# Decayed-neighbour layer: weight matrix applied after the aggregation instead of before it

## The chip, the cores and the metric

One core of a Trainium2 chip runs the kernel. The metric is the device time of one execution in microseconds (us), lower is better. TensorE (PE) multiplies, VectorE (DVE), ScalarE (ACT) and GpSimd (POOL) do the rest, and the queue of SyncE (SP) starts nearly all transfers.

## What is computed

The reference, cut to what matters (x is 4096 x 64, adj is 4096 x 4096 float32 with one entry in about a thousand set, weight is 64 x 64):

```python
h = jnp.maximum(_layernorm(x, axis=-1), 0.0)
support = h @ weight
mask = (adj != 0).astype(support.dtype)
rank = jnp.cumsum(mask, axis=1)
deg = rank[:, -1:]
k = jnp.minimum(deg, 100.0)
pos = rank - (deg - k)
w = mask * jnp.where(pos > 0, 0.5 ** (k - pos), 0.0)
x = x + (w @ support + bias)
```

So each neighbour counts with a power of one half: the last neighbour of a row with 1, the one before it with 1/2, and so on.

## The kernel before

**Tiling.** The 4096 rows of adj are four supers of 1024 rows (8 tiles of 128). The columns are cut from the right into 32 blocks of 127 and a tail of 32, so a super has 33 steps. Within a block 127 partitions hold columns and partition 0 holds a carry, the count of neighbours seen so far. Two streams run beside each other: stream 0 does supers 0 and 2, stream 1 does supers 1 and 3 two steps behind (`DELAY = 2`). `ENTRIES` lists the 132 steps (stream, step) in the order in which every engine goes through them, numbered i; k is the step of stream 0 at that point.

**One entry.** PE transposes eight 128 x 128 pieces of adj into `tr_ps` (L612). DVE turns them into a 0/1 mask, `mask_t` (L448). PE multiplies the mask by a matrix of counts into `cnt_ps`, in two halves g = 0, 1 of 512 columns (L629). ACT takes the exponential of each half into `wts` (L380, `encode`). DVE reads row 0 of `wts` back into row 0 of the stream's next mask, the carry (L466; L462 in two halves where a stream runs alone). PE multiplies `wts` by the support rows `sp` of the block (L644, `products`) and accumulates in `acc_ps`. The next count of the same stream needs the carry, so there is a loop exponential, carry, count, exponential through three engines, once in two entries. `LAGS`, `FROM`, `FLUSH` and `DEFER` say which products stand behind which entry (the lists `MADE` and `LAST`), `NEAR` from when on masks are made two steps ahead, `SLOTS` how many `wts` buffers a stream has.

**Making the support rows.** x is loaded once, as `x_sb`, 8 rows to a partition (256 KB for a super; L259, L368). There are four sets e of eight blocks. For each, DVE sums and centres (L471, L493), ACT squares (L387), DVE sums the squares (L475), POOL raises to the power -1/2 and scales (`scale`, L310 to L319), PE transposes (L574), ACT rectifies into `h_t` (L398), DVE copies the 32 columns that two sets share (L499), PE multiplies by the weights (L587, L590), ACT and DVE split the product into a high and a low part, `sp` (L405 and L481), which keeps precision in the fast float32 format. Written lists (`SUM_AT`, `SQUARE_AT`, `SQUARES_AT`, `TURN_AT`, `RECTIFY_AT`, `OVERLAP_AT`, `MULTIPLY_AT`, `HIGH_AT`, `LOW_AT`) place each step behind an entry: DVE's by i, those of ACT and PE by 2i + g. The first set's sums stand ahead of the first mask on DVE (L535 to L539). `FILL` and `WARM_UPS` are matmuls with no use for the result (L566, L666).

**End of a super.** ACT copies `acc_ps` out (L420; DVE L523 for the last), PE transposes it back (`turn`, L653), DVE adds its high and its low half to `x_sb`, to which POOL has added the bias, in two instructions for each group (L517, L519), and the super is stored. The first products of the stream's next super wait for these adds (L640). `FLUSH` brings stream 0's last products forward at the very end.

**Transfers.** adj is loaded in 32 chunks of four blocks, four buffers in all, two for a stream. The first four chunks come in nine pieces, each with a semaphore `fine_landed`, with x between them. Chunk i is issued when the last entry of chunk i - 4 has been transposed (L283); a store waits in the same queue (L254).

Of the kernel before, what the change touches and what calls it, by code (L numbers as in the profile page):

```python
# [7 lines left out]
P = 128  # L8
MAX_NEIGH = 100
EPS = 1e-5  # L10


def decayed_neighbour_layer(nc, x, adj, weight, bias, out):

# [38 lines left out]
    NEAR = (7, 4)  # L53
    LAGS = (1, 7)
    FROM = (4, 7)
    FLUSH = 3
    DEFER = 1
    SLOTS = (6, 9)
    SETS = SUPERS
    LB = BLOCKS // SETS  # L60
    WARM_UPS = 9
    FILL = (3, 4, 4, 4, 0, 0, 0, 0)


    SUM_AT = (None, 0, 1, 4)
    SQUARE_AT = (None, 3, 5, 13)
    SQUARES_AT = (None, 0, 2, 6)
    TURN_AT = (2, 11, 14, 23)
    RECTIFY_AT = (2, 11, 13, 23)
    OVERLAP_AT = (None, 4, 6, 8)  # L70
    MULTIPLY_AT = (2, 13, 16, 26)
    HIGH_AT = (5, 16, 19, 29)
    LOW_AT = (3, 8, 12, 14)
# [4 lines left out]
    assert TAIL == 32 and LB == 8 and SETS == 4  # L78
# [17 lines left out]
    with ctx:  # L96
# [8 lines left out]
        mask_tail = sb("mask_tail", [P, BR], BF16)  # L105
# [3 lines left out]
        xc = sb("xc", [P, 3, TILES, D], F32)  # L109
        scratch = sb("scratch", [P, 2, GR], F32)  # L110
        h_t = sb("h_t", [2 * D, 2, ROWS + TAIL], F32)
        stat = sb("stat", [P, 4, SETS, TILES], F32)
        power = sb("power", [P, TILES], F32)
        w_raw = sb("w_raw", [2 * D, D], F32)
        w_sb = sb("w_sb", [2 * D, D], F32)
        bias_sb = sb("bias_sb", [P, D], F32)
        ident = sb("ident", [P, P], F32)
# [5 lines left out]
        no_carry = sb("no_carry", [P, 1], F32)  # L123
# [6 lines left out]
        ht_zeroed = sem("ht_zeroed")  # L130
# [3 lines left out]
        fine_landed = [sem(f"fine_landed{i}") for i in range(2 * BUFS + 1)]  # L134
# [7 lines left out]
        ident_ready = sem("ident_ready")  # L142
        offset_ready = sem("offset_ready")
        no_carry_ready = sem("no_carry_ready")
        warm_ready = sem("warm_ready")
        cnt_tail_ready = sem("cnt_tail_ready")
        w_ready = sem("w_ready")
        x_summed = sem("x_summed")
        centred = [sem(f"centred{e}") for e in range(SETS)]
# [3 lines left out]
        scaled = [sem(f"scaled{e}") for e in range(SETS)]  # L153
        x_transposed = sem("x_transposed")
        ht_ready = sem("ht_ready")
        overlap_ready = sem("overlap_ready")
        sup_product = sem("sup_product")
# [9 lines left out]
        turned = [[sem(f"turned{st}{g}") for g in range(2)] for st in range(2)]  # L167
        x_biased = sem("x_biased")
        high_added = [[sem(f"high_added{st}{g}") for g in range(2)] for st in range(2)]
# [45 lines left out]
        def copy_of(st, g):  # L215

            return xc[:, g].rearrange("p t d -> p (t d)") if st else scratch[:, g]

        def first_block(e):
            return BLOCKS - (e + 1) * LB + 1  # L220

# [17 lines left out]
        def _(sp_):  # L239
# [21 lines left out]


            columns(0, 0, 1).then_inc(fine_landed[8], 16)
            columns(0, 1, 2).then_inc(fine_landed[0], 16)
            load_x(2)
            columns(1, 0, 2).then_inc(fine_landed[2], 16)
            columns(0, 2, 4).then_inc(fine_landed[1], 16)
            load_x(1)
            columns(1, 2, 4).then_inc(fine_landed[3], 16)
            load_x(0)  # L270
            sp_.dma_start(bias_sb[:], bias.rearrange("(a d) -> a d", a=1).broadcast_to([P, D])).then_inc(bias_landed, 16)
            columns(2, 4, 6).then_inc(fine_landed[4], 16)
            columns(3, 4, 6).then_inc(fine_landed[6], 16)
            columns(2, 6, 8).then_inc(fine_landed[5], 16)
            columns(3, 6, 8).then_inc(fine_landed[7], 16)
            stored = []
            for i in range(BUFS, len(CHUNK_ORDER)):
                free = last_entry(*CHUNK_ORDER[i - BUFS])
                for row, at in LAST.items():
                    if at + 4 <= free and row not in stored:  # L280
                        store(*row)
                        stored.append(row)
                sp_.wait_ge(tr_done, PLACES[free] + 1)  # L283
                c = CHUNK_ORDER[i][2]
                columns(i, c * CB, (c + 1) * CB).then_inc(adj_landed[i % BUFS], 16)
            for row in LAST:
# [10 lines left out]
        def _(pool):  # L297
# [12 lines left out]
            def scale(e, tiles):  # L310

                pool.wait_ge(sq_summed, e + 1)
                pool.tensor_scalar(stat[:, 2, e], stat[:, 2, e], D * EPS, None, ALU.add).then_inc(root_ready, 1)
                pool.wait_ge(root_ready, 2 * e + 1)
                pool.tensor_tensor(stat[:, 3, e], stat[:, 2, e], power[:], ALU.pow).then_inc(root_ready, 1)  # L315
                pool.wait_ge(root_ready, 2 * e + 2)
                for t in range(0, TILES, tiles):
                    at = xc[:, e % 3, t:t + tiles]
                    pool.tensor_tensor(at, at, per_row(stat[:, 3, e, t:t + tiles], D), ALU.mult).then_inc(scaled[e], 1)  # L319
# [417 lines left out]
```

## Time and profile before

| what | value |
|---|---|
| median of 3 runs | 223.17 us (222.1 to 224.16) |
| the profiled execution, its own time | 222.56 us |
| its span, first to last instruction | 220.8 us |
| PE busy | 204.2 us (92%) |
| ACT busy | 190.8 us (86%) |
| DVE busy | 189.8 us (86%) |
| POOL busy | 28.9 us (13%) |
| moved by DMA | 69.68 MB, mean 316 GB/s |
| mean granted TensorE clock | 0.991 |

Matmuls are pipelined, so a busy PE is not a PE at its peak. Busy shares are means over a start, a long steady stretch with two ends of supers in it, and an end. The durations of neighbouring instructions on DVE and ACT overlap by some hundredths of a microsecond, so a queue of them advances by a little less than the sum.

### The profile page before, as it was taken

The page shows a single profiled execution, that of the slowest core. Times are in us where ns is not written, and L with a number is a line of the kernel's source. Part 1 is how long each engine was busy: PE and PEld are TensorE (multiplying, and loading weights), DVE is VectorE, ACT ScalarE, POOL GpSimd, SP SyncE. Part 2 cuts the span into 40 slices and gives each one's busy share as a digit, 9 for nine tenths or more (in the row PEclk, how much of TensorE's full clock was granted, in tenths as well). Part 3 has the DMA queues.
Part 4 walks back from the last instruction along what each step waited for, and adds up shares of the span by engine and source line. Part 5 has one row for each costly group of instructions (what it writes and reads, how often), then busy time and mean ns, then how long its engine had stood idle before and what let it go on. Part 6 is the DMA issues. An engine that isn't in the chain of part 4 may idle for free.

```text
span 220.8 us, 4502 instructions
## 1 busy us (share of the span) xinstructions
PE 204.2 (92%) x1691; PEld 141.6 (64%) x1722; DVE 189.8 (86%) x307; ACT 190.8 (86%) x289; POOL 28.9 (13%) x64
## 2 busy tenths in 40 slices
PE   7669888889999999999998999989999999999993
PEld 2346677766666666666665666666666666666662
DVE  7667968789999999999988799889999999999655
ACT  2446878879999999999998799969999999999860
POOL 5625648920000000000000000000000000000000
PEclk9988999999999999999999999999999999999999
DMA  6999999999899999999989799959999999900002
GB/s 197 345 351 353 347 374 389 380 379 364 288 392 373 391 376 392 392 388 385 319 293 361 256 395 387 385 179 353 385 390 385 389 385 390 386 26 0 3 0 96
DMA packets 40101, 69.68 MB, mean 316 GB/s; under 512 B 2064, under 2 KB 35088, under 8 KB 40080
## 3 DMA queue, kind: packets, MB, share of 16 engines
q1 hardware_dynamic: 39632, 68.96, 87.0%
q10 hardware_dynamic: 448, 0.43, 0.6%
q8 instruction: 14, 0.23, 0.4%
q14 instruction: 7, 0.06, 0.1%
HBM read 68.34 MB, written 1.05 MB: 314 GB/s over the span
## 4 chain that ended last, share of the span: by engine, by line
ACT 72%; PE 12%; DVE 6%; DMA 4%; issue 2%; SPq 1%; another core or an unknown queue 1%; DVEq 0%
ACT wts L380 70%; DMA adj_sb<-in_adj 4%; PE acc_ps L587 3%; PE tr_ps L612 3%; PE acc_ps L644 2%; DVE mask_t L448 2%; PE cnt_ps L629 2%; DVE x_sb L517 1%; DVE mask_t L466 1%; PE acc_ps L666 1%; DVE x_sb L519 1%; SPq L248 1%; ACT scratch L420 1%; ACT sp L405 1%
## 5 line engine op out<-in xcount | busy, mean ns | idle before, releaser
L380 ACT ACTIVATE wts<-cnt_ps,offset 128x512 fp32r<-128x512 f32 x264 | 177.2, 688 | 17.0 <-PE cnt_ps L629 13.6
L644 PE MATMUL acc_ps<-wts,sp 128*128 128x512 f32 x264 | 103.8, 479 | 1.7 <-DVE x_sb L519 1.1
L466 DVE TENSOR_SCALAR mask_t<-wts 1x1024 bf16<-1x1024 int32 x122 | 83.8, 687 | 17.2 <-ACT wts L380 9.2
L448 DVE TENSOR_SCALAR mask_t<-tr_ps 128x1024 bf16<-128x1024 bf16 x128 | 86.0, 673 | 3.3 <-PE tr_ps L612 3.1
L629 PE MATMUL cnt_ps<-mask_t,cnt_rest 128*128 128x512 bf16 x219 | 84.4, 388 | 4.1 <-ACT wts L380 2.4
L612 PE MATMUL tr_ps<-ident_h,adj_sb 128*128 128x128 bf16 x1056 | 80.4, 219 | 2.8 <-DVE mask_t L448 1.7
L612 PEld LDWEIGHTS tr_ps<-ident_h,adj_sb 128*128 128x128 bf16 x1056 | 70.2, 98 | 18.6 <-issue 2.3
L644 PEld LDWEIGHTS acc_ps<-wts,sp 128*128 128x128 f32 x264 | 49.7, 190 | 6.7 <-DVE x_sb L519 2.7
L629 PEld LDWEIGHTS cnt_ps<-mask_t,cnt_rest 128*128 128x128 bf16 x248 | 24.9, 101 | 38.2 <-ACT wts L380 31.1
L587 PE MATMUL acc_ps<-w_sb,h_t 128*128 128x64 f32 x64 | 9.8, 280 | 1.3 <-ACT h_t L398 1.3
L587 PEld LDWEIGHTS acc_ps<-w_sb,h_t 128*128 128x128 f32 x64 | 9.3, 201 | 2.3 <-ACT h_t L398 1.6
L363 POOL TENSOR_TENSOR x_sb<-x_sb,bias_sb 128x128 f32<-128x128 f32 x16 | 9.1, 607 | 0.3 <-POOL cnt_tail L354 0.3
L319 POOL TENSOR_TENSOR xc<-xc,stat 128x128 f32<-128x128 f32 (+1 forms) x14 | 7.1, 538 | 0.3
L315 POOL TENSOR_TENSOR stat<-stat,power 128x8 f32<-128x8 f32 x4 | 6.7, 1670 | 0.3
L398 ACT ACTIVATE h_t<-acc_ps 64x512 f32<-64x512 f32 x8 | 5.0, 624 | 1.7 <-PE acc_ps L574 1.4
L566 PE MATMUL acc_ps<-mask_tail 128*128 128x512 bf16 x9 | 3.9, 613 | 1.5 <-DVE mask_tail L525 1.5
L475 DVE TENSOR_REDUCE stat<-scratch 128x8 f32<-128x512 f32 x4 | 2.7, 676 | 2.8 <-ACT scratch L387 2.8
L387 ACT ACTIVATE scratch<-xc 128x512 f32<-128x512 f32 x4 | 2.5, 624 | 2.7 <-DVE xc L493 2.7
L517 DVE TENSOR_TENSOR x_sb<-acc_ps,x_sb 128x256 f32<-128x256 f32 x8 | 3.3, 414 | 1.7 <-PE acc_ps L653 1.7
L666 PE MATMUL acc_ps<-mask_tail 128*128 128x512 bf16 x14 | 4.4, 434 | 0.2 <-issue 0.2
L519 DVE TENSOR_TENSOR x_sb<-acc_ps,x_sb 128x256 f32<-128x256 f32 x8 | 3.4, 425 | 0.3
L629 PE MATMUL cnt_ps<-mask_t,cnt_first 128*128 128x512 bf16 x8 | 2.7, 383 | 0.8 <-DVE mask_t L448 0.8
(61 smaller groups left out, 55.5 us busy)
## 6 DMA issues: line engine op xcount, KB each, us to landing
adj_sb<-in_adj SPq DMA_DIRECT2D x24, 2036.0 KB, 9.7
adj_sb<-in_adj SPq DMA_DIRECT2D x4, 2160.0 KB, 11.0
adj_sb<-in_adj SPq DMA_DIRECT2D x4, 1016.0 KB, 11.3
adj_sb<-in_adj SPq DMA_DIRECT2D x3, 1020.0 KB, 9.6
x_sb<-in_x SPq DMA_DIRECT2D x3, 256.0 KB, 9.0
out_x<-x_sb SPq DMA_DIRECT2D x3, 256.0 KB, 2.2
adj_sb<-in_adj SPq DMA_DIRECT2D x1, 512.0 KB, 4.5
adj_sb<-in_adj SPq DMA_DIRECT2D x1, 508.0 KB, 5.8
```

The costliest lines, as they stand in the source:

```text
L315: pool.tensor_tensor(stat[:, 3, e], stat[:, 2, e], power[:], ALU.pow).then_inc(root_ready, 1)
L319: pool.tensor_tensor(at, at, per_row(stat[:, 3, e, t:t + tiles], D), ALU.mult).then_inc(scaled[e], 1)
L363: pool.tensor_tensor(at, at, bias_sb[:].unsqueeze(1).broadcast_to([P, 2, D]), ALU.add).then_inc(x_biased, 1)
L380: act.activation(wts[st][:, j % SLOTS[st], group(g)], cnt_ps[:, g], ACT.Exp, bias=offset[:, kind:kind + 1], scale=LN2).then_inc(wts_ready, 1)
L448: dve.tensor_scalar(dst, tr_ps[st][0:rows], 0.0, None, ALU.not_equal).then_inc(mask_ready, 1)
L466: dve.tensor_scalar(dst, fields, CAP, 2.0 ** -23, ALU.min, ALU.mult).then_inc(carry_ready, 1)
L519: dve.tensor_tensor(tiles_of(q, g), parts[:, :, 1], tiles_of(q, g), ALU.add).then_inc(rows_summed[st][g], 1)
L587: end = pe.matmul(acc_ps[:, 2 + e % 2, b * D:(b + 1) * D], h_t[:, e % 2, at:at + P], w_sb[:], start=True, stop=True)
L612: end = pe.transpose(tr_ps[st][:, t * P:(t + 1) * P], words[:, :, 1], ident_h[:])
L629: pe.matmul(cnt_ps[:, g], weights[:], counts[:, group(g)], start=True, stop=True).then_inc(counted, 1)
L644: end = pe.matmul(acc_ps[:, 2 * st + g], sp[:, BLOCKS - n], wts[st][:, j % SLOTS[st], group(g)], start=n == 0, stop=True, skip_group_check ...
L666: pe.matmul(acc_ps[:, 0], mask_tail[:, 0:P], mask_tail[:, group(0)], start=True, stop=True)
```

## The change

- x is loaded a second way: `xb`, 33 blocks in the rows that the blocks of adj's columns have (128 partitions x 64 numbers for each block, in pieces of 256 bytes), normalised in place. `x_sb` is now loaded late, behind chunks 9, 10, 19 and 20, and only receives bias and sums.
- The sets are uneven: blocks 31 and 32, then 24 to 30, 16 to 23, 8 to 15, 0 to 7. Three sets are loaded among the first pieces, two behind chunks 4 and 8.
- `sp` is the rectified, normalised x itself, split in two (ACT `high`: Relu of `xb`; DVE `low`: max with 0, minus the high part). The transposes of x, `h_t`, rectify, overlap and the products with the weights are gone, as is one 2112-wide memset on DVE.
- At the end of a super PE multiplies the copied sums by the stacked weights (`multiply`, four matmuls with 64 columns) in place of the four transposes; DVE adds once for each group in place of twice.
- The first pieces of adj are eleven in place of nine, more of them of one block. Lists, lags, `FILL`, `SLOTS`, `FLUSH` and `NEAR` change; the carry of the tail has one buffer for each stream.

The diff, cut to its core:

```diff
-    NEAR = (7, 4)
-    LAGS = (1, 7)
-    FROM = (4, 7)
-    FLUSH = 3
-    SLOTS = (6, 9)
-    FILL = (3, 4, 4, 4, 0, 0, 0, 0)
-    SUM_AT = (None, 0, 1, 4)
-    SQUARE_AT = (None, 3, 5, 13)
-    SQUARES_AT = (None, 0, 2, 6)
-    HIGH_AT = (5, 16, 19, 29)
-    LOW_AT = (3, 8, 12, 14)
+    NEAR = (7, 3)
+    LAGS = (3, 4)
+    FROM = (5, 0)
+    FLUSH = 1
+    SLOTS = (8, 8)
+    SETS = ((31, 33), (24, 31), (16, 24), (8, 16), (0, 8))
+    FILL = (4, 1, 2, 1)
+    SUM_AT = (None, 1, 4, 12, 30)
+    SQUARE_AT = (2, 7, 11, 29, 65)
+    SQUARES_AT = (1, 3, 7, 16, 33)
+    HIGH_AT = (6, 11, 24, 43, 79)
+    LOW_AT = (1, 5, 13, 21, 39)
+    PIECES = ((0, 0, 1), (0, 1, 2), (1, 0, 1), (0, 2, 3), (1, 1, 2), (0, 3, 4), (1, 2, 4), (2, 4, 6), (3, 4, 6), (2, 6, 8), (3, 6, 8))
+    SETS_AFTER = (2, 4, 7)
+    BLOCKS_AFTER = (4, 8)
+    ROWS_AFTER = (9, 10, 19, 20)
...
+            def load_blocks(e):
+                b0, b1 = SETS[e]
+                if b0 == 0:
+                    sp_.dma_start(xb[:, 0], x[0:P, :]).then_inc(xb_landed[e], 16)
+                    b0 = 1
+                rows = bass.AP(x.tensor, (TAIL - 1 + (b0 - 1) * BC) * D, [[D, P], [BC * D, b1 - b0], [1, D]])
+                sp_.dma_start(xb[:, b0:b1], rows).then_inc(xb_landed[e], 16)
...
             def scale(e):
                 pool.wait_ge(sq_summed, e + 1)
+                pool.tensor_scalar(at, at, D * EPS, 2.0 ** (-2 * SHIFT) / D, ALU.add, ALU.mult).then_inc(root_ready, 1)
+                pool.tensor_tensor(root, at, power[:, 0:b1 - b0], ALU.pow).then_inc(root_ready, 1)
+                pool.memset(stat[0:1, 3, max(b0, 1):b1], 0.0).then_inc(root_ready, 1)
+                for b in range(b0, b1, 2):
+                    to = min(b + 2, b1)
+                    pool.tensor_tensor(xb[:, b:to], xb[:, b:to], per_row(stat[:, 3, b:to], D), ALU.mult
+                                       ).then_inc(scaled[e], 1)
...
             def high(e):
+                act.wait_ge(scaled[e], (b1 - b0 + 1) // 2)
+                act.activation(sp[:, set_of(e), 0:D], xb[:, set_of(e)], ACT.Relu).then_inc(high_ready, 1)
...
             def low(e):
                 dve.wait_ge(high_ready, e + 1)
+                dve.scalar_tensor_tensor(sp[:, set_of(e), D:2 * D], xb[:, set_of(e)], 0.0, sp[:, set_of(e), 0:D],
+                                         ALU.max, ALU.subtract).then_inc(parts_ready, 1)
...
             def add_rows(st, g, s):
-                dve.tensor_tensor(tiles_of(q, g), parts[:, :, 0], tiles_of(q, g), ALU.add).then_inc(high_added[st][g], 1)
-                dve.wait_ge(high_added[st][g], s + 1)
-                dve.tensor_tensor(tiles_of(q, g), parts[:, :, 1], tiles_of(q, g), ALU.add).then_inc(rows_summed[st][g], 1)
+                sums = acc_ps[:, 2 * st + g, 0:GT * D].rearrange("p (t d) -> p t d", d=D)
+                dve.tensor_tensor(tiles_of(q, g), sums, tiles_of(q, g), ALU.add).then_inc(rows_summed[st][g], 1)
...
             sum_x(0)
             centre(0)
-            sum_squares(0)
...
-            def turn(st, g, s):
+            def multiply(st, g, s):
                 pe.wait_ge(acc_copied[st][g], s + 1)
                 for t in range(GT):
-                    end = pe.transpose(acc_ps[:, 2 * st + g, t * P:(t + 1) * P], copy_of(st, g)[:, t * P:(t + 1) * P], ident[:])
+                    end = pe.matmul(acc_ps[:, 2 * st + g, t * D:(t + 1) * D], copy_of(st, g)[:, t * P:(t + 1) * P], w_sb[:],
+                                    start=True, stop=True)
```

## Rows read from the trace of the kernel before

**Rows 1.** Chain of waits that ended last, by engine, whole span.
```profile
ACT 72%; PE 12%; DVE 6%; DMA 4%; issue 2%; SPq 1%; another core or an unknown queue 1%; DVEq 0%
```

**Rows 2.** Groups by line, shapes apart: total busy us, mean ns, idle before.
```profile
L380 ACT ACTIVATE wts<-cnt_ps,offset 128x512 fp32r<-128x512 f32 x264 | 177.2, 688 | 17.0 <-PE cnt_ps L629 13.6 <-remote 2.2
L448 DVE TENSOR_SCALAR mask_t<-tr_ps 128x1024 bf16<-128x1024 bf16 x128 | 86.0, 673 | 3.3 <-PE tr_ps L612 3.1
L466 DVE TENSOR_SCALAR mask_t<-wts 1x1024 bf16<-1x1024 int32 x122 | 83.8, 687 | 17.2 <-ACT wts L380 9.2
...
L587 PE MATMUL acc_ps<-w_sb,h_t 128*128 128x64 f32 x64 | 9.8, 280 | 1.3 <-ACT h_t L398 1.3
...
L315 POOL TENSOR_TENSOR stat<-stat,power 128x8 f32<-128x8 f32 x4 | 6.7, 1670 | 0.3
L319 POOL TENSOR_TENSOR xc<-xc,stat 128x128 f32<-128x128 f32 x12 | 5.8, 511 | 0.2
L398 ACT ACTIVATE h_t<-acc_ps 64x512 f32<-64x512 f32 x8 | 5.0, 624 | 1.7 <-PE acc_ps L574 1.4
...
L493 DVE SCALAR_TENSOR_TENSOR xc<-stat,x_sb 128x512 f32<-128x512 f32 x4 | 2.9, 732 | 0.1
L481 DVE SCALAR_TENSOR_TENSOR sp<-acc_ps,no_carry,sp 128x512 fp32r<-128x512 f32 x4 | 2.9, 730 | 0.0
L405 ACT ACTIVATE sp<-acc_ps,no_carry 128x512 fp32r<-128x512 f32 x4 | 2.7, 687 | 0.8 <-PE acc_ps L590 0.4 <-PE acc_ps L587 0.4
...
L475 DVE TENSOR_REDUCE stat<-scratch 128x8 f32<-128x512 f32 x4 | 2.7, 676 | 2.8 <-ACT scratch L387 2.8
...
L387 ACT ACTIVATE scratch<-xc 128x512 f32<-128x512 f32 x4 | 2.5, 624 | 2.7 <-DVE xc L493 2.7
```

**Rows 3.** Timeline of ACT in the first 50 us: start, us, instruction, idle before.
```profile
7.96 1.27 ACT L380 ACTIVATE wts<-cnt_ps,offset 128x512 fp32r<-128x512 f32 x2 [1.86 <-PE cnt_ps L629]
...
17.83 0.69 ACT L380 ACTIVATE wts<-cnt_ps,offset 128x512 fp32r<-128x512 f32 x1 [3.71 <-PE cnt_ps L629]
...
20.93 3.82 ACT L380 ACTIVATE wts<-cnt_ps,offset 128x512 fp32r<-128x512 f32 x6 [0.19 <-PE cnt_ps L629]
...
37.23 2.50 ACT L380 ACTIVATE wts<-cnt_ps,offset 128x512 fp32r<-128x512 f32 x4
...
47.44 8.08 ACT L380 ACTIVATE wts<-cnt_ps,offset 128x512 fp32r<-128x512 f32 x12
```

**Rows 4.** Timeline of all engines, first 22 us.
```profile
6.73 0.68 DVE L448 TENSOR_SCALAR mask_t<-tr_ps 128x1024 bf16<-128x1024 bf16 x1
...
14.05 1.07 PE L612 MATMUL tr_ps<-ident_h,adj_sb 128*128 128x128 bf16 x16 [0.45 <-DMA adj_sb<-in_adj]
```

**Rows 5.** Landing of the x loads (L259), issue to landing.
```profile
DMA to landing us min/median/max: 5.8/9.0/9.8
```

**Rows 6.** PE by stretch: us, busy (x), granted clock, DMA share, GB/s.
```profile
4.00:8.00 4.00, 3.17 (x19) 1.00 1.10 329
...
15.60:18.80 3.20, 2.98 (x11) 0.51 1.09 351
```

**Rows 7.** Timeline of DVE, 22 to 50 us.
```profile
47.63 0.73 DVE L481 SCALAR_TENSOR_TENSOR sp<-acc_ps,no_carry,sp 128x512 fp32r<-128x512 f32 x1
```

**Rows 8.** All engines by stretch: PE, PEld, DVE, ACT, POOL busy, clock, DMA, GB/s.
```profile
160.00:180.00 20.00, 19.93 (x177) 13.80 (x179) 18.81 (x31) 19.85 (x31) 0.00 (x0) 1.00 1.05 387
```

**Rows 9.** DMA issues from 155 to 156 us: size, us to landing.
```profile
adj_sb<-in_adj SPq DMA_DIRECT2D x1, 2036.0 KB, 12.3
```

**Rows 10.** Timeline around the end of stream 0's first super.
```profile
115.91 0.58 ACT L420 COPY scratch<-acc_ps 128x512 f32<-128x512 f32 x1
...
122.75 3.41 ACT L380 ACTIVATE wts<-cnt_ps,offset 128x512 fp32r<-128x512 f32 x5 [1.60 <-PE cnt_ps L629]
```

**Rows 11.** Timeline of the last 8 us.
```profile
214.69 1.41 PE L644 MATMUL acc_ps<-wts,sp 128*128 128x512 f32 x5
...
218.04 0.42 DVE L519 TENSOR_TENSOR x_sb<-acc_ps,x_sb 128x256 f32<-128x256 f32 x1
```

More of the change, by code:

```diff
@@ L152, in decayed_neighbour_layer @@
         root_ready = sem("root_ready")
[L153 to L157, printed above, removed]
+        scaled = [sem(f"scaled{e}") for e in range(len(SETS))]
         high_ready = sem("high_ready")
@@ L367, in _ @@
         def _(act):
-            act.dma_start(x_sb[:, SUPERS - 1], x[N - ROWS:N, :].rearrange("(p t) d -> p t d", p=P)
-                          ).then_inc(x_landed[SUPERS - 1], 16)
             act.wait_ge(warm_ready, 1)
-            act.activation(stat[:, 3, 3], stat[:, 3, 3], ACT.Exp).then_inc(warm_ready, 1)
-            for h in range(2):
-                act.dma_start(w_raw[h * D:(h + 1) * D], weight[:, :]).then_inc(w_landed, 16)
+            act.activation(stat[:, 1], stat[:, 1], ACT.Exp).then_inc(warm_ready, 1)
             def encode(i, g):
@@ L444, in mask @@
                 if n == BLOCKS:
-                    dst, rows = mask_tail[0:TAIL], TAIL
+                    dst, rows = mask_tail[st][0:TAIL], TAIL
                 else:
@@ L600, in transpose @@
                     if n < BLOCKS:
-                        if j == 0 and st == 0:
-                            pe.wait_ge(fine_landed[2 * BUFS], 16)
-                        elif place < BUFS:
-                            pe.wait_ge(fine_landed[2 * place + k // 2], 16)
+                        if place < BUFS:
+                            piece = [at for at, (of, b0, _) in enumerate(PIECES) if (of, b0) == (place, n)]
+                            if piece:
+                                pe.wait_ge(fine_landed[piece[0]], 16)
                         elif k == 0:
@@ L624, in count @@
                         pe.wait_ge(carry_ready, CARRIES[st, j - 1, g])
-                    weights, counts = (cnt_tail, mask_tail) if n == BLOCKS else (cnt_rest, mask_t[st][:, n % 2])
+                    weights, counts = (cnt_tail, mask_tail[st][0:TAIL + 1]) if n == BLOCKS else (cnt_rest, mask_t[st][:, n % 2])
                 if i:
                     pe.wait_ge(wts_ready, 2 * i + g - 1)
-                pe.matmul(cnt_ps[:, g], weights[:], counts[:, group(g)], start=True, stop=True).then_inc(counted, 1)
+                pe.matmul(cnt_ps[:, g], weights[0:counts.shape[0]], counts[:, group(g)], start=True, stop=True).then_inc(counted, 1)
             def products(i, g):
```

221 lines of the change are left out of this document (63 added, 158 removed).

## The prediction

> **What bounds the kernel now.** I read the chain of waits first: 72% of it is ACT [rows 1], nearly all exponentials. The groups by line say why: 264 exponentials of 688 ns, while DVE has a mask (673 ns) and a carry (687 ns) for each pair of them [rows 2]. In the steady stretch ACT is busy 19.85 us of 20 and DVE 18.81 [rows 8], so both are nearly full; twelve exponentials advance by 8.08 us, 0.68 each [rows 3]. 264 x 0.68 = 179.5 us is the floor. The other 41 us of the 220.8 are: the time to the first exponential, 7.96 [rows 3]; what lies between the first and the steady stretch; the two ends of supers in the middle; the end. I count exponentials from zero. Numbers 0 and 1 stand at 7.96, number 4 at 17.83, numbers 6 to 11 from 20.93, number 20 at 37.23, number 30 at 47.44 [rows 3]. PE and POOL are bounds only in the start. The transfers run at 387 GB/s in the steady stretch [rows 8], just what the streams eat, but arrive ahead of use.
>
> **Start, up to exponential 20.** I walk the new program through the engines in its own order with the durations of before.
>
> *The first mask is late.* Before, DVE makes it at 6.73 [rows 4]. Now DVE must first sum and centre set 0, which stands in the SP queue behind 1532 KB of adj and is itself 64 KB: 1596 KB in all. Before, the first x load of the SP queue landed 5.8 us after its issue at 2.2 (the least of the three [rows 5]), at 8.0, with 1564 KB up to its end. So set 0 lands near 8.3, two short instructions of 128 numbers take 0.6 (an estimate from 676 and 732 ns for 512 numbers [rows 2]), the mask starts at 8.9 and the first exponential at 10.05: 2.1 later than before.
>
> *The wait for the third block goes.* Before, PE waited for adj until 14.05 [rows 4]; number 4 came at 17.83. Now the third block is a piece of its own with 2104 KB up to its end; at the 329 GB/s of before [rows 6] and with 2.7 us up to the first byte it lands near 9.3, before PE asks (12.8). Two entries at 2.5 us each (7.96 to 10.44 before, latency of the lone stream) bring exponential 4 to 15.7.
>
> *DVE is then blocked.* Behind entry 1 it has sum, centre of set 1, the squares' sum of set 0 (done 18.1) and then low of set 0, which waits for POOL and for ACT's high behind entry 3. POOL's chain: add 0.2, power, memset 0.1, one product of 0.5 [rows 2], and four handovers of 0.1; then high and low, 0.27 each. The power of 8 numbers takes 1.67 [rows 2]; of 2 numbers it takes between 0.2 and 1.67. I take 0.6, since the work is a quarter. DVE is free at 20.5; behind it wait the mask and the carry of the next entries, and with them PE and ACT. Exponential 8 starts at 22.6, against about 22.2 before.
>
> *Up to number 20.* Sum and centre of set 2 (1.2 advance), squares' sum 1 and 2 (0.55 and 0.6), low 1, which waits for POOL (power 1.67, four products) until 28.9, and six products ahead of the second count of entry 8 (six x 0.22 = 1.3; five take 1.41 with the last one's drain [rows 11]). That brings number 20 to 35.3 against 37.23 [rows 3]: **-1.9 us**. What makes it no worse in spite of the late start is what PE and ACT lost: 64 products with the weights (9.8 us), and eight rectify instructions of 0.62 (5.0 us) [rows 2].
>
> **From 20 to the steady stretch.** Before, numbers 20 to 30 took 10.2 us for ten times 0.68, 3.4 extra. Since ACT and DVE are both full, an instruction set into either costs its advance, except a low that runs beside the high of the same entry. After number 20 the new lists set in: on ACT high 2, 3, 4 (0.6 each from 687 ns) and square 3, 4 (0.55 from 624 ns) = 2.9; on DVE sum and centre twice (1.15 each after DVE's slack of 0.1), squares' sums twice (0.5), low 2 (0.6), low 3 and 4 beside their highs = 3.9 [rows 2]. Together 6.8, so **+3.4 us**. Bounds: 2.9 if DVE's part hides, 8.1 if the lows show as well. I stay at 6.8, because the two rectify, high and low instructions of numbers 20 to 30 before sum to about what was lost there.
>
> **The two ends of supers.** Each costs some 3.05 us: two copies of ACT (0.58 each, 1.07 advance) [rows 10] and 2.0 of waiting, made of four adds on DVE (0.42 each [rows 11]), after which PE's products and the next count follow and ACT resumes at 122.75 [rows 10]. Two adds go: 0.85 each end, **-1.7 us**. Four products with 64 columns (280 ns before for such a one [rows 2]) stand in for four transposes with 128; the same within 0.1 (an estimate: both are four short matmuls with a weight load each). The new lags move both ends but leave the distance between copy, multiply, add and next product as it was. Bounds: 0 (PE's backlog hides it) to -2.4.
>
> **The end.** After the last exponential five products for each half stood (14.69 to 16.10 for g = 1 [rows 11]); now two, since stream 1 lags 4 instead of 7: three x 0.22 less for each half. DVE's last copy waited for these. Two more products stand ahead of the counts of entry 130 (+0.2). The last group's two adds, the second at 218.04 [rows 11], become one. Walked through: last add ends at 217.5 instead of 218.46: **-0.9 us**, bounds -0.3 to -1.5.
>
> **Transfers.** xb adds 1.08 MB, and x_sb's 1 MB moves from the start into the steady stretch. A chunk has 13.6 us from issue to first use (five steps of its stream of 2.72); late in the run it lands after 12.3 [rows 9], so 1.3 is left. Two x loads behind chunks 19 and 20 are 0.7 us each at 387 GB/s [rows 8], but the stores no longer hold chunks 20 and 24 back by about 2 us. I take 0, bounds 0 to +2. In the start, with packets of 508 bytes to 2 KB, 329 GB/s were moved [rows 6], later 387 [rows 8]. The Trainium skill (DMA: Bandwidth & Descriptors, Specifications and "Why small descriptors are slow") asks for at least 512 bytes and puts 27% overhead on one of 256; by that xb would take about 3.6 us of transfer in place of 2.8, which changes no term here as long as set 0 (64 KB) is the only one that is waited for.
>
> **Sum.** -1.9 + 3.4 - 1.7 - 0.9 = -1.1 us on the profiled execution's 222.56: 221.5. The median of the runs is 223.17, 0.6 above the profiled one, so the forecast is 0.7% under the median. A measurement of this kernel tells about 1% from no change.
>
> **Rivals.**
> *A, the sum:* 221.5, own range 219.5 to 223.5; 0.40.
> *B, DVE's inserted work hides.* At 47.63 before, a low of 0.73 [rows 7] and a short one behind it cost the run of twelve exponentials nothing. If after number 20 only ACT's 2.9 count, the sum is 3.9 lower: 217.6. Against it: that low ran beside a high. 0.27.
> *C, slower: the blocked start.* The early entries are a single chain through PE, DVE and POOL, and DVE stands in it twice, for set 0 of x and for low 0. Before, the granted clock fell to 0.51, the lower level of 1.2 GHz, for 3.2 us [rows 6], after PE had been mostly idle from 11.6 to 14. Now PE is mostly idle from 7 to 9.6 and again until 22, with fewer fills. At the lower level a count takes 0.25 longer and eight transposes 0.45; five of the first and three of the second on the chain are 2.6. The power at its full 1.67 adds 1.1, a landing of set 0 one us later 1.0. Sum +4.7, 226.2. It decides if low 0 ends after 22.5. For it: a long row of waits; against it: the same fall cost little before. 0.21.
> The Trainium skill (TensorE: Matmul & The Clock Gate, Part 1) has the lower level as the state at rest, released by activity; by it C's clock term would be paid, and this trace agrees in that the fall followed idle time.
> *D, adj is late.* If the extra 1.5 MB behind chunk 4 pass the 1.3 us left, PE waits for chunks late in each super: +2, 223.5. For it: 12.3 of 13.6. 0.12.
>
> **Numbers.** Faster by over 1% (under 220.9): B and a third of A, 0.40. Slower by over 1% (above 225.4): C, 0.21. The rest, 0.39. Range 216.5 to 226.
>
> **What would show it.** First mask at 8.9 and first exponential at 10 (else the landing step is wrong); a DVE wait of 2 to 3.5 us for ACT's high before 21; exponential 20 at 35; PE idle before transposes on adj only below 1 us in total; ACT gaps behind entries 12, 16, 30, 33 of DVE's size (none: B); at ends of supers 2.2 us lost; the last add one in a group. The forecast is wrong if steady exponentials stop being 0.68 apart, or if the clock stays at the lower level beyond 24 us.

## The result and the profile after

The changed kernel takes 227.48 us (median of 4 runs, 226.17 to 228.47) beside 223.56 for the kernel before in the same session: ratio 1.0193, 95% interval 1.0152 to 1.0234. Timed again later the ratio was 1.0215 (1.0158 to 1.0271). It is slower by about 2%, where 221.5 was forecast. The profiled execution took 226.17 us, its span is 224.1 (before 222.56 and 220.8), so 3.3 us of the loss stand in this trace; the rest of the median lies in how the executions of the changed kernel differ among themselves, which the experiments take up.

The page of the changed kernel: busy times, the clock in 40 slices, the chain by engine, and three groups that answer to [rows 1, 2].

```profile
PE 203.4 (91%) x1635; PEld 138.1 (62%) x1665; DVE 183.9 (82%) x298; ACT 185.4 (83%) x282; POOL 32.9 (15%) x69
...
PEclk9969559999999999999999999999999999999999
...
DVE 46%; PE 32%; DMA 8%; ACT 6%; issue 4%; SPq 1%; POOL 1%; DVEq 1%; another core or an unknown queue 0%; POOLq 0%
...
L375 ACT ACTIVATE wts<-cnt_ps,offset 128x512 fp32r<-128x512 f32 x264 | 177.3, 687 | 27.4 <-PE cnt_ps L558 25.3
...
L581 PE MATMUL acc_ps<-w_sb,scratch 128*128 128x64 f32 x64 | 8.0, 276 | 0.6 <-ACT scratch L397 0.6
...
L319 POOL TENSOR_TENSOR stat<-stat,power 128x8 f32<-128x8 f32 (+2 forms) x5 | 7.6, 1520 | 0.4
```

ACT and DVE each do 5 to 6 us less than before, yet the span is longer: ACT's exponentials take the same 177 us and wait 27.4 us for PE's counts instead of 17.0. Note also L581: 64 instructions for the 32 products that the code writes (four supers, two groups, four products each). The chain's switch from ACT 72% to DVE 46% means little, since in the steady stretch both are on the loop and exponentials still come 0.68 apart.

The number of an exponential is the best ruler. Start of the numbered exponential in us, taken from ACT's timelines; the last column is the changed kernel minus before.

```
number   before   changed   difference
0          7.96     10.65      +2.69
8         22.18     22.11      -0.07
20        37.23     36.15      -1.08
30        47.44     45.12      -2.32
38        52.77     51.08      -1.69
60        67.74     66.43      -1.30
84        84.05     85.24      +1.19
118      107.17    108.67      +1.50
180      154.64    156.77      +2.13
250      202.19    204.35      +2.16
263      212.62    215.81      +3.19
end      220.8     224.1       +3.3
```

The start, as forecast, is late at first and ahead at number 20. Timeline of ACT in the changed kernel:

```profile
10.65 1.26 ACT L375 ACTIVATE wts<-cnt_ps,offset 128x512 fp32r<-128x512 f32 x2 [8.33 <-PE cnt_ps L558]
...
22.11 1.26 ACT L375 ACTIVATE wts<-cnt_ps,offset 128x512 fp32r<-128x512 f32 x2 [1.09 <-PE cnt_ps L558]
...
36.15 2.75 ACT L375 ACTIVATE wts<-cnt_ps,offset 128x512 fp32r<-128x512 f32 x4 [0.41 <-PE cnt_ps L558]
```

Up to number 118 the two terms forecast (-1.9 and +3.4) sum to +1.5, and +1.50 is what stands there; but the parts are about -1.1 and +2.6, so two errors of 0.8 cancel, which is luck. Nearly all of the +2.6 falls between numbers 60 and 84 (-1.30 to +1.19), where the last set is made. ACT there:

```profile
70.55 0.63 ACT L382 ACTIVATE scratch<-xb 128x512 f32<-128x512 f32 x1
71.59 4.21 ACT L375 ACTIVATE wts<-cnt_ps,offset 128x512 fp32r<-128x512 f32 x6 [0.41 <-remote]
76.03 5.56 ACT L375 ACTIVATE wts<-cnt_ps,offset 128x512 fp32r<-128x512 f32 x8 [0.24 <-PE cnt_ps L558]
81.50 0.62 ACT L387 ACTIVATE sp<-xb 128x512 fp32r<-128x512 f32 x1
82.02 2.62 ACT L375 ACTIVATE wts<-cnt_ps,offset 128x512 fp32r<-128x512 f32 x4
85.24 16.35 ACT L375 ACTIVATE wts<-cnt_ps,offset 128x512 fp32r<-128x512 f32 x24 [0.60 <-PE cnt_ps L558]
```

The square and the high part add 1.15 us to ACT's queue, and the three gaps are 1.25, together the 2.4 to 2.5 that are lost; DVE has four instructions of the same set in this stretch (0.66 to 0.70 each). That this work is the cause is read from the trace; no run leaves it out.

Behind number 118 nothing came back. First, the tail blocks. Timeline around stream 0's tail block (a count on 33 rows, the product behind it, the next count, ACT):

```profile
112.44 0.37 PE L558 MATMUL cnt_ps<-mask_tail,cnt_tail 33*128 33x512 bf16 x1
112.74 0.74 PE L572 MATMUL acc_ps<-wts,sp 128*128 128x512 f32 x2
...
113.41 0.39 PE L558 MATMUL cnt_ps<-mask_tail,cnt_tail 33*128 33x512 bf16 x1
...
113.73 0.62 PE L541 MATMUL tr_ps<-ident_h,adj_sb 128*128 128x128 bf16 x8
113.84 7.01 ACT L375 ACTIVATE wts<-cnt_ps,offset 128x512 fp32r<-128x512 f32 x10 [0.29 <-PE cnt_ps L558]
```

Elsewhere a product starts 0.03 us behind the start of a count and transposes 0.22 to 0.23; here the product starts 0.30 behind, the transposes behind the second count 0.32, and ACT idles 0.29. Second, the end of a super, to be read against [rows 10] and these of the kernel before (PE's transposes, the first and the last of DVE's four adds):

```profile
117.81 1.04 PE L653 MATMUL acc_ps<-ident,scratch 128*128 128x128 f32 x8
...
120.04 0.40 DVE L517 TENSOR_TENSOR x_sb<-acc_ps,x_sb 128x256 f32<-128x256 f32 x1
...
121.27 0.42 DVE L519 TENSOR_TENSOR x_sb<-acc_ps,x_sb 128x256 f32<-128x256 f32 x1
```

The changed kernel:

```profile
125.75 1.95 PE L581 MATMUL acc_ps<-w_sb,scratch 128*128 128x64 f32 x16
...
127.95 2.04 ACT L375 ACTIVATE wts<-cnt_ps,offset 128x512 fp32r<-128x512 f32 x3 [1.29 <-PE cnt_ps L558]
128.03 0.73 DVE L476 TENSOR_TENSOR x_sb<-acc_ps,x_sb 128x256 f32<-128x256 f32 x2
...
130.46 1.35 ACT L375 ACTIVATE wts<-cnt_ps,offset 128x512 fp32r<-128x512 f32 x2 [0.47 <-PE cnt_ps L558]
```

DVE now spends 0.73 us on the adds, as forecast, but PE spends 1.95 on 16 instructions where eight transposes had taken 1.04; the count behind them is late and ACT waits 1.29 before the adds have even begun.

### The profile page after: what moved, and what is told of

The parts are those of the page before. It is cut to its first block, busy times and chain, and to the rows that moved or that the text cites. A ratio compares the mean times of both kernels' runs of the same rounds, so it can differ in the third digit from the quotient of the medians.

```text
span 224.1 us, 4366 instructions
## 1 busy us (share of the span) xinstructions
PE 203.4 (91%) x1635; PEld 138.1 (62%) x1665; DVE 183.9 (82%) x298; ACT 185.4 (83%) x282; POOL 32.9 (15%) x69
## 4 chain that ended last, share of the span: by engine, by line
DVE 46%; PE 32%; DMA 8%; ACT 6%; issue 4%; SPq 1%; POOL 1%; DVEq 1%; another core or an unknown queue 0%; POOLq 0%
DVE mask_t L442 22%; DVE mask_t L424 20%; PE acc_ps L572 10%; PE cnt_ps L558 10%; PE tr_ps L541 9%; DMA adj_sb<-in_adj 6%; ACT wts L375 5%; PE acc_ps L581 3%; DMA xb<-in_x 2%; SPq L241 1%; DVE stat L446 1%; ACT scratch L397 1%; DVEq L441 1%; DVE xb L450 1%; DVE mask_t L438 1%
## 5 line engine op out<-in xcount | busy, mean ns | idle before, releaser
L375 ACT ACTIVATE wts<-cnt_ps,offset 128x512 fp32r<-128x512 f32 x264 | 177.3, 687 | 27.4 <-PE cnt_ps L558 25.3
L541 PE MATMUL tr_ps<-ident_h,adj_sb 128*128 128x128 bf16 x1056 | 83.3, 224 | 3.5 <-DVE mask_t L424 2.7
L541 PEld LDWEIGHTS tr_ps<-ident_h,adj_sb 128*128 128x128 bf16 x1056 | 72.4, 101 | 20.3 <-DVE mask_t L424 3.1
L326 POOL TENSOR_TENSOR xb<-xb,stat 128x128 f32<-128x128 f32 (+1 forms) x17 | 9.4, 578 | 0.4
L581 PE MATMUL acc_ps<-w_sb,scratch 128*128 128x64 f32 x64 | 8.0, 276 | 0.6 <-ACT scratch L397 0.6
L581 PEld LDWEIGHTS acc_ps<-w_sb,scratch 128*128 128x128 f32 x64 | 7.6, 192 | 1.0 <-ACT scratch L397 0.9
L319 POOL TENSOR_TENSOR stat<-stat,power 128x8 f32<-128x8 f32 (+2 forms) x5 | 7.6, 1520 | 0.4
L446 DVE TENSOR_REDUCE stat<-xb 128x8 f32<-128x512 f32 (+2 forms) x5 | 2.9, 579 | 5.2 <-DMA xb<-in_x 5.2
L476 DVE TENSOR_TENSOR x_sb<-acc_ps,x_sb 128x256 f32<-128x256 f32 x8 | 3.2, 414 | 3.7 <-PE acc_ps L581 3.5
L521 PE MATMUL acc_ps<-mask_tail 128*128 128x512 bf16 x9 | 4.0, 627 | 1.5 <-DVE mask_tail L482 1.5
L387 ACT ACTIVATE sp<-xb 128x512 fp32r<-128x512 f32 (+2 forms) x5 | 2.7, 550 | 2.7 <-POOL xb L326 2.7
L459 DVE SCALAR_TENSOR_TENSOR sp<-xb,sp 128x512 fp32r<-128x512 f32 (+2 forms) x5 | 3.0, 590 | 2.2 <-ACT sp L387 2.2
## 6 DMA issues: line engine op xcount, KB each, us to landing
adj_sb<-in_adj SPq DMA_DIRECT2D x24, 2036.0 KB, 11.4
```

The costliest lines, as they stand in the source:

```text
L319: pool.tensor_tensor(root, at, power[:, 0:b1 - b0], ALU.pow).then_inc(root_ready, 1)
L326: pool.tensor_tensor(xb[:, b:to], xb[:, b:to], per_row(stat[:, 3, b:to], D), ALU.mult).then_inc(scaled[e], 1)
L375: act.activation(wts[st][:, j % SLOTS[st], group(g)], cnt_ps[:, g], ACT.Exp, bias=offset[:, kind:kind + 1], scale=LN2).then_inc(wts_ready, 1)
L446: dve.tensor_reduce(stat[:, 0, set_of(e)], xb[:, set_of(e)], X, ALU.add).then_inc(x_summed, 1)
L521: pe.matmul(acc_ps[:, 0], mask_tail[0][:, 0:P], mask_tail[0][:, group(0)], start=True, stop=True)
L541: end = pe.transpose(tr_ps[st][:, t * P:(t + 1) * P], words[:, :, 1], ident_h[:])
```

## The experiments

All are one step from the changed kernel unless said otherwise. The ratio is to the kernel before, runs of the same session; the changed kernel's own is 1.0193 to 1.0215.

**Tail counts on all rows.**

```diff
-                    weights, counts = (cnt_tail, mask_tail[st][0:TAIL + 1]) if n == BLOCKS else ...
+                    weights, counts = (cnt_tail, mask_tail[st]) if n == BLOCKS else ...
...
+            dve.memset(mask_tail[1][:].bitcast(F32), 0.0).then_inc(tail_zeroed, 1)
```

> The new kernel with one thing undone: the counts of the tail block use all 128 rows (a buffer zeroed for each stream) instead of 33. Theory (a matmul on 33 rows does not run beside its neighbours on 128 rows: the product behind it started 0.3 us later and ACT waited 0.29 us, four times): the ACT gaps of 0.29 us behind each tail go, 0.9 to 1.2 us less in all. Rival (the gaps come from elsewhere, such as a late carry): gaps and time stay, within 0.3 us.

Median 225.23, ratio 1.0141 (1.0077 to 1.0205). ACT runs through the place of the first tail without a gap:

```profile
107.91 15.07 ACT L375 ACTIVATE wts<-cnt_ps,offset 128x512 fp32r<-128x512 f32 x22
```

From number 118 to 180 it needs 47.34 us in place of 48.10, from 250 to 263 11.19 in place of 11.46: 1.0 us in all. The theory holds.

**The same from the other side: the kernel before with 33-row counts.**

```diff
-                    weights, counts = (cnt_tail, mask_tail) if n == BLOCKS else ...
+                    weights, counts = (cnt_tail, mask_tail[0:TAIL + 1]) if n == BLOCKS else ...
-                pe.matmul(cnt_ps[:, g], weights[:], ...
+                pe.matmul(cnt_ps[:, g], weights[0:counts.shape[0]], ...
```

> The kernel before with the tail's counts on 33 rows instead of 128, nothing else. Theory (the change of row count costs a gap behind each): ACT gaps of 0.2 to 0.3 us behind three or four of the tails, the time 0.6 to 1.2 us longer. Rival (it only hurts in the new kernel's order): within 0.3 us of before.

Median 224.49, ratio 1.0075 (1.0042 to 1.0107), with the same pattern in its timeline:

```profile
112.32 0.39 PE L629 MATMUL cnt_ps<-mask_tail,cnt_tail 33*128 33x512 bf16 x1
112.63 0.73 PE L644 MATMUL acc_ps<-wts,sp 128*128 128x512 f32 x2
...
113.72 4.18 ACT L380 ACTIVATE wts<-cnt_ps,offset 128x512 fp32r<-128x512 f32 x6 [0.29 <-PE cnt_ps L629]
```

The difference to before grows by 0.5 between numbers 118 and 180 and by 0.3 between 250 and 263; the gap itself is the same in both kernels. The ratio holds more than that, because the kernel before has two kinds of executions as well, and this run has more of the long kind. Its profiled execution lost 1.4 us by number 4. PE from 14 to 20 us (us, busy, clock, DMA share, GB/s), the kernel before and then this run:

```profile
14.00:20.00 6.00, 5.73 (x43) 0.72 1.09 351
```

```profile
14.00:20.00 6.00, 5.71 (x30) 0.50 1.09 351
```

The granted clock stayed at its lower level for all of this stretch. In the same session the kernel before took 222.2 to 222.8 us in six executions with a mean clock of 0.988 to 0.992 and 223.3 to 224.9 in five with 0.982 to 0.984 (one took 220.97, at 1.0). So in the kernel before the clock of the start is worth some 1.5 us, as far as one profile of each kind and the mean clocks tell; like beside like, this run is 0.6 to 1.0 us slower, which fits the 0.8 of the trace.

**First mask ahead of set 0's sums.**

```diff
-    SUM_AT = (None, 1, 4, 12, 30)
+    SUM_AT = (0, 1, 4, 12, 30)
...
-            sum_x(0)
-            centre(0)
```

> The new kernel with sum and centre of set 0 placed behind the first mask and carry on DVE instead of ahead of the first mask. Theory: the first exponential comes at 8.0 instead of 10.65, the entries up to exponential 7 come some 2 us earlier, and 1.5 to 2.5 us of it remain at exponential 20 and at the end. Rival (the start is held by what follows: low 0 behind POOL, the third block's landing): the first exponential is early, but exponential 20 moves by under 0.5 us.

Median 227.49, ratio 1.0245 (1.016 to 1.0331): nothing gained. The theory was right up to number 20, the rival in what is left at the end. The first exponential comes at 7.23 and number 20 at 33.73, 2.4 us ahead of the changed kernel; but number 38 stands at 51.06 against 51.08. PE's waits for adj, in the changed kernel up to 60 us and in this run:

```profile
PEld tr_ps L541 <- DMA adj_sb<-in_adj: 0.4, 1, 0.4
```

```profile
PEld tr_ps L539 <- DMA adj_sb<-in_adj: 9.0, 7, 2.3
```

The changed kernel's one wait ends at 50.08, just ahead of number 38, and this run's sixth at 50.18. So near 50 us the transfers bound what a faster start can win. As it stands, the changed kernel is held by them there for 0.4 us only.

**Fills for the clock in the start.**

```diff
-    FILL = (4, 1, 2, 1)
+    FILL = (14, 5, 5, 2, 16, 2, 0, 5)
```

> The new kernel with 49 instead of 8 matmuls without use in its first eight entries, placed where PE waits. Theory (the clock): the granted clock of 11 to 33 us, now 0.53 to 0.72, comes to 0.9 or more, counts and transposes there halve, and 1.5 to 3 us go, with less spread between runs. Rival (DVE and POOL hold the chain, PE's length is hidden): the clock rises and the time falls by under 0.7 us.

Median 228.66, ratio 1.0261 (1.019 to 1.0332). PE from 11 to 33 us (us, busy, clock, DMA share, GB/s), first the changed kernel, then this one:

```profile
11.00:33.00 22.00, 15.08 (x98) 0.69 1.12 329
```

```profile
11.00:33.00 22.00, 18.87 (x132) 0.92 1.12 329
```

The clock rises from 0.69 to 0.92; number 20 moves from 36.15 to 35.82 only, before any long wait for adj, and number 38 stands at 51.34. The rival holds up to number 20: the chain there goes through DVE and POOL. What the 41 added matmuls cost on PE themselves was not separated from what the clock gave. The smaller spread that was expected did not come (226.52 to 229.23).

**xb in wide packets**, with the first mask early. It loads other rows of x than the reference asks for, in contiguous runs.

```diff
-                rows = bass.AP(x.tensor, (TAIL - 1 + (b0 - 1) * BC) * D, [[D, P], [BC * D, b1 - b0], [1, D]])
+                r0 = min((b0 - 1) * P, N - (b1 - b0) * P)
+                rows = x[r0:r0 + (b1 - b0) * P, :].rearrange("(p t) d -> p t d", p=P)
```

> The new kernel with the first mask ahead of set 0's sums and with xb's blocks loaded as contiguous 0.5 to 2 KB runs, the same bytes in far fewer packets (other rows of x than those of the reference, so the sums are of other numbers). Theory (the transfers hold exponential 38 at 51.1 whatever the start does, in part because of the 256-byte packets): set 0 lands earlier, chunks land 0.5 to 1.5 us earlier, and exponential 38 comes at 49.6 to 50.6, with PE's waits for adj (9.0 us in the run with the first mask alone) down by a third or more. Rival (packet size is not it, the bytes in the queue are): exponential 38 stays at 51.1 within 0.2.

Median 225.96, ratio 1.0143 (1.0069 to 1.0217); its two shorter executions took 224.58 and 224.72, those of the run before with the first mask alone 226.08 and 226.21. Number 38 comes at 49.40 in place of 51.06, and the waits for adj fall from 9.0 to 7.5 us:

```profile
PEld tr_ps L540 <- DMA adj_sb<-in_adj: 7.5, 6, 1.9
```

PE from 11 to 33 us in the same run, with the columns as above:

```profile
11.00:33.00 22.00, 14.65 (x110) 0.84 1.10 348
```

From 11 to 33 us 348 GB/s are moved in place of 329, which the run with the first mask alone moves as well. Some 3200 packets of 256 bytes are loaded ahead of number 38; as an estimate, their 0.8 MB would take 2.1 us at 387 GB/s, and number 38 comes 1.7 earlier without them. The packet records of the changed kernel from 11 to 33 us say the same: one of 256 bytes took 20.6 ns on average, one of 2036 bytes 90.8, which is 11.4 for 256, a factor of 1.8. The Trainium skill (DMA: Bandwidth & Descriptors, "Why small descriptors are slow") puts the fixed cycles of a 256-byte packet at an overhead of 27%, beside a second cost for its metadata; these records show some 80% in all, and the measurement decides. The theory holds for the size; the fall of the waits, 17%, missed the third that was expected, so the bytes in the queue remain a limit.

**Transposes in place of the products by the weights**; the weights are left out of the computation.

```diff
-                    end = pe.matmul(acc_ps[:, 2 * st + g, t * D:(t + 1) * D], copy_of(st, g)[:, t * P:(t + 1) * P], w_sb[:],
-                                    start=True, stop=True)
+                    end = pe.transpose(acc_ps[:, 2 * st + g, t * P:(t + 1) * P], copy_of(st, g)[:, t * P:(t + 1) * P], ident[:])
```

> The new kernel with the four products by the weights at the end of a super replaced by four transposes, as before; the weights are left out of the computation. Theory (a float32 product is two PE instructions, a transpose one: 16 took 1.95 us where 8 transposes took 1.04): each of the two ends of supers in the middle gives back 0.8 to 0.9 us, the end of the run 0.5 to 1.0, together 2.1 to 2.8. Rival (the ends wait for something else, so that fewer adds and shorter PE work both hide): under 0.7 us in all.

Median 224.17, ratio 1.0064 (1.0038 to 1.009), and ten runs between 223.74 and 224.43. Numbers 118 to 180 need 47.00 us in place of 48.10, and the stretch behind the start of number 263 6.9 in place of 8.3: 2.5 us. The products were what ate the saved adds, and with transposes in their place the spread is gone too. Behind number 263 this run needs 1.3 us less than the kernel before, so the last stretch gains what was forecast for it once the doubled products are out.

**The products in the fast float32 format**, which keeps the computation and loses precision.

```diff
+        w_r = sb("w_r", [2 * D, D], FR)
+        sums_r = sb("sums_r", [P, 4, GR], FR)
...
-            return scratch[:, 2 * st + g]
+            return sums_r[:, 2 * st + g]
...
-                    end = pe.matmul(acc_ps[...], copy_of(st, g)[:, t * P:(t + 1) * P], w_sb[:],
+                    end = pe.matmul(acc_ps[...], copy_of(st, g)[:, t * P:(t + 1) * P], w_r[:],
```

> The new kernel with the products by the weights in the fast float32 format (copied sums and weights rounded to it, so less precise) and all else the same. Theory (the double PE instruction of a full float32 product is the cost of the ends): 16 instructions become 8, about 1 us for 8, and 1.5 to 2.8 us go, near the run with transposes in their place. Rival (a product with 64 columns is bound by its weight load in either format): 8 instructions still take 1.7 us or more and under 0.7 us goes.

Median 224.66, ratio 1.0104 (1.0067 to 1.0142), four runs within 0.22 us.

```profile
L586 PE MATMUL acc_ps<-w_r,sums_r 128*128 128x64 f32 x32 | 5.2, 305 | 0.6 <-ACT sums_r L402 0.6
...
125.92 1.06 PE L586 MATMUL acc_ps<-w_r,sums_r 128*128 128x64 f32 x8
```

Half the instructions, half the time: 1.06 for eight. From 118 to 180 0.75 us go, behind 263 0.9. In this profile the clock had fallen to its lower level (0.50 from 218 us on), and the last eight took twice as long:

```profile
217.92 2.05 PE L586 MATMUL acc_ps<-w_r,sums_r 128*128 128x64 f32 x8
```

So the 0.9 is less than the format gives at one level of the clock; why this run stays 0.5 us above the one with transposes is not settled beyond that.

**Stream 0's products one entry behind.**

```diff
-    LAGS = (3, 4)
+    LAGS = (1, 4)
```

> The new kernel with stream 0's products one entry behind instead of three (as before), stream 1's still four behind. Theory (eight products ahead of the counts of entry 130 and six ahead of those of entry 131 are PE's length in the end): entry 130 is left with six, entry 131 with four, the exponentials 260 to 263 come 0.4 to 0.7 us earlier than in the new kernel relative to number 250, and the time falls by as much. Rival (the end waits on carries and on the 33-row counts): under 0.2 us.

Ratio 1.0217 (1.0147 to 1.0287); the median, 226.73, says nothing within the spread. From number 250 to 263 the trace has 10.77 us in place of 11.46, so 0.7 us, as expected; behind it nothing changes. The span is only 0.2 us shorter, since this execution stood 0.4 us later at number 38; whether the new lag does that is open.

**The changed kernel again.**

> The new kernel unchanged, timed again. Theory (the clock in the last 8 us decides between two groups of runs): the runs fall into two groups near 226.3 and 228.6, those of the higher group with a mean granted clock lower by 0.01 or more; a profile of the higher group has a granted clock near 0.5 behind the last exponential and 16 products by the weights in 2.9 us or more instead of 2.0. Rival (the spread is not the clock's): the groups do not differ in their clock.

Median 227.22: runs at 226.10, 226.22 and 226.50 with mean clocks of 0.974 to 0.982, and at 227.95, 229.08 and 229.20 with 0.949 to 0.955. The profiled one is of the second group. At number 263 it stands with the first profile within 0.1 us (215.86 against 215.81); its end is 1.8 later. PE by stretches behind that (us, busy, clock, DMA share, GB/s):

```profile
216.00:220.00 4.00, 3.42 (x21) 0.89 0.00 0
220.00:226.00 6.00, 3.21 (x16) 0.50 0.24 87
```

PE's timeline there:

```profile
217.08 2.00 PE L581 MATMUL acc_ps<-w_sb,scratch 128*128 128x64 f32 x16 [0.55 <-ACT scratch L397]
...
219.71 3.51 PE L581 MATMUL acc_ps<-w_sb,scratch 128*128 128x64 f32 x16
```

and the first profile of the changed kernel in the same place:

```profile
216.00:220.00 4.00, 3.44 (x26) 1.00 0.00 0
...
220.00:224.00 4.00, 1.43 (x12) 0.97 0.37 131
```

with, in PE's timeline:

```profile
219.38 2.05 PE L581 MATMUL acc_ps<-w_sb,scratch 128*128 128x64 f32 x16
```

The last 16 take 3.51 us at the lower level (1.2 GHz), 2.05 at the upper. PE was partly idle just before the fall, 3.42 us busy of 4, but so it was in the execution without a fall (3.44). So the fall explains the longer executions, while what decides between the two is not shown here.

**Transposes without use in the end of the run**, to hold the clock.

```diff
+                warm((0, 0, 24, 16)[i - 128] if i >= 128 else 0)
...
+            warm(16)
             multiply(0, 0, 1)
```

> The new kernel with 56 short transposes without use (55 ns each) in the end of the run, where PE waits: 24 ahead of the counts of entry 130, 16 ahead of those of 131, 16 ahead of the first product by the weights. Theory (runs of the new kernel differ by 2.5 us because the granted clock falls in the last 8 us in some of them, and the double products are on the path there): the runs lie within 1 us of each other, near 226.5, the median 0.5 to 1.5 us below the new kernel's 227.5. Rival (the spread comes from the start or the transfers): two groups of runs 2.5 us apart stay.

Median 228.71, six runs between 228.60 and 228.98: the spread is gone, but at the high end. PE by stretches:

```profile
218.00:220.00 2.00, 1.87 (x23) 1.00 0.00 0
220.00:222.00 2.00, 2.00 (x18) 1.00 0.00 0
```

The timelines of PE and ACT ahead of it:

```profile
211.00 1.50 PE L593 MATMUL tr_ps<-ident_h,cnt_rest 128*128 128x128 bf16 x24
...
214.68 1.26 ACT L375 ACTIVATE wts<-cnt_ps,offset 128x512 fp32r<-128x512 f32 x2 [3.24 <-PE cnt_ps L558]
```

The clock stays at its upper level, yet number 263 comes 2.3 us later (218.13). The transposes did not fill idle time: PE has eight products to do ahead of those counts, and is itself the path. The expected level was wrong. The spread went as the theory said, with the clock held in the one execution that was profiled; the two groups at 2.5 us that the rival expected are not there.

**Five parts mended at once** (full tail rows, first mask early, stream 0 one behind, fast format, x_sb behind chunks 17, 18, 21, 22), and the same **with seven first pieces of adj in place of eleven**.

```diff
-    LAGS = (3, 4)
+    LAGS = (1, 4)
...
-    SUM_AT = (None, 1, 4, 12, 30)
+    SUM_AT = (0, 1, 4, 12, 30)
...
-    ROWS_AFTER = (9, 10, 19, 20)
+    ROWS_AFTER = (17, 18, 21, 22)
...
+    PIECES = ((0, 0, 1), (0, 1, 2), (1, 0, 2), (0, 2, 4), (1, 2, 4), (2, 4, 8), (3, 4, 8))
+    SETS_AFTER = (1, 3, 5)
```

> The new kernel with five of its parts mended: full rows in the tail's counts, first mask ahead of set 0's sums, stream 0's products one entry behind, products by the weights in the fast float32 format, x_sb loaded behind chunks 17, 18, 21, 22. Theory (costs add up: tails -0.9, lag -0.6, ends and last products -2 on the profiled run of 226.2, start hidden behind the transfers): 222 to 223.2, level with the kernel before within 0.5%, with runs close together. Rival (another limit takes over, such as the transfers in the middle): 224 or more.

> The same combination with the first chunks of adj in seven pieces instead of eleven, so fewer packets of 508 bytes and earlier room in the SP queue. Theory (the transfers hold exponential 38 at 51.1 us, packets and queue in part): exponential 38 comes 0.5 to 1.0 us earlier and the time falls by as much, in spite of a later start. Rival (bytes alone count): within 0.3 us of the other combination.

The first: median 222.04 of 12 runs (221.55 to 222.83), ratio 0.996 (0.9934 to 0.9986), at the lower edge of what was expected. The second: 221.58, ratio 0.9963 (0.9927 to 0.9998). Both beat the kernel before by some 0.4%, the second barely outside its interval, with less precise products by the weights. The late x_sb has no run of its own.

The second's mechanism did not show: number 38 stands at 51.32 against 51.12. It was not tested either. PE from 11 to 33 us, first combination and then second, with the columns as above, and the second's waits for adj:

```profile
11.00:33.00 22.00, 13.39 (x105) 0.92 1.12 329
```

```profile
11.00:33.00 22.00, 14.69 (x97) 0.77 1.08 359
```

```profile
PEld tr_ps L545 <- DMA adj_sb<-in_adj: 5.5, 3, 3.5
```

With fewer small packets more is moved, 359 GB/s for 329. But a larger piece lands later: PE's first wait, 3.5 us, ends at 13.04, number 20 comes at 36.06 in place of 34.41, and the last wait for adj is over at 30.3. So number 38 is late through the start here, and not held by the transfers. What the second wins in its trace lies behind number 263: 6.9 us in place of 7.35, where the first's clock had fallen. A faithful float32 product in this combination was not tried.

## Why the prediction was wrong

Forecast: 221.5, faster by 0.7% of the median; measured: slower by about 2%, above the range (216.5 to 226). The 0.7% sets a sum that starts from the profiled execution against the median; like beside like, -1.1 us is 0.5%. By its own steps:

- **First mask, third block, blocked DVE.** Forecast: mask at 8.9, first exponential 10.05, number 8 at 22.6. Measured: 9.42, 10.65, 22.11. DVE waits 2.17 us for high of set 0, forecast 2 to 3.5, and is free at 20.3, forecast 20.5. The power on 2 numbers takes 0.72, forecast 0.6. This step held within 0.6 us.
- **Number 20.** Forecast 35.3, measured 36.15: -1.1 in place of -1.9. The clock, given only to rival C, lay at 0.69 from 11 to 33 us; raising it to 0.92 won 0.3 of the 0.8.
- **From 20 on.** Forecast +3.4; from number 20 to 118 the difference moves from -1.1 to +1.5, by 2.6. The trace agrees that sets inserted late cost their advance. But the bound that the transfers set at number 38 was not in the prediction: it stood at 51.06 to 51.52 in the changed kernel and its nine variants with 256-byte packets of xb, behind a wait for adj in all but the last combination, and at 49.40 in the variant without such packets. In the changed kernel the wait cost 0.4 us; it is a start made faster that it takes back. Rival D looked for late adj behind chunk 19; where adj was late, it was ahead of number 38.
- **The two ends of supers: the step that failed.** "Four products with 64 columns ... stand in for four transposes with 128; the same within 0.1". Forecast -1.7, measured about 0. The row was there to refute it: L587 stands with 64 instructions [rows 2] for the 32 products that the code writes, so a full float32 product is two PE instructions of about 280 ns, a transpose only one. The prediction took the mean of one instruction for the price of one product. DVE's saving was right in size (0.73 for two adds) and hidden behind PE's +0.9: the count that ACT waits for stands behind the products. With the doubling gone and full rows in the tails, the first combination, which has another lag too, needs 46.1 us from number 118 to 180 where the kernel before needs 47.4, so the two ends then give some 1.3 of the 1.7.
- **The end: failed too.** Forecast -0.9, measured +1.1 behind number 250 (+1.0 up to number 263, +0.1 behind it). Three parts: the lag of 3 puts more products ahead of the counts (0.7, forecast 0.2); two of the four pairs of 33-row tails (0.3); 32 product instructions in place of 16 transposes in the last stretch (1.4), which took back the saved adds and products.
- **Not priced at all:** the 33-row counts, 1.0 us in all. The diff shows them; the prediction put them at nothing without a reason.
- **Median.** The profiled execution was of the lower group. In the higher group, half of the ten executions, the clock falls in the last 6 us, where the double products are on the path, for some 2 us more; this is seen in one profile of the changed kernel and in that of the run with wide packets (3.51 us for the last 16 there too), and told from the mean clocks for the others. Rival C had the clock as its mechanism and 226.2 as its time, near the result, but placed it in the start. Its own sign, low 0 ending after 22.5, did not come (20.3), and more clock there won 0.3 us; that its time is near is luck. Its time also lies outside the range given with it. What the prediction held against C, that the same fall of the clock cost little before, does not stand: in the profiled execution of the kernel before with 33-row counts it cost 1.4 us by number 4.

Sum in the trace: +1.5 up to number 118, +0.6 tails and ends up to 180, +1.1 the end, about 3.3 with rounding. Against the forecast of -1.1 that is 4.4 us too much: 2.5 the doubled products, 1.0 the 33-row counts, 0.5 the lag, each by its own run; the remaining 0.4 is not assigned.

## What to carry to other kernels

Count instructions, not calls: divide a group's count by the calls in the code before pricing a replacement, because a float32 product and a float32 transpose of the same operands are not the same number of PE instructions. Before a gain in the start is booked, ask what the transfers allow at the point where the start ends; here they took back 2.4 us in full. And where only part of the executions is slower, look at the clock in the stretch where PE is on the path; one profile shows one of the two cases. The kernel before has such a stretch in its start, the changed one in its end.

## What the runs showed of the hardware

- Behind a matmul on 33 rows a product on 128 rows starts 0.27 us later (0.30 against 0.03 from start to start) and transposes 0.1 later (0.32 against 0.22), in both kernels; with 128 rows and zeros in them the gap is gone. Why PE does so stays open.
- Packets of 256 bytes cost about 1.8 times the time of wide ones for their bytes: 20.6 ns against 11.4; without them number 38 came 1.7 us earlier, for 0.8 MB.
- A full float32 product with 64 columns is two PE instructions, in the fast format one: eight products took 1.95 us and 1.06.
- The power on GpSimd takes 0.72 us for 2 numbers a partition and 1.48 for 7 in the changed kernel, so it does grow with its length.
